# Graph attention over 8192 nodes: row parameters gathered from device memory, first tile's masks interleaved with landings, four low table groups on GpSimd

## The diff under test

Psi, gamma and tau are no longer made by selection matmuls and copies. Two transposes put them on a few partitions, ScalarE copies them out, SyncE writes three tables to device memory and broadcasts tau back; GpSimd gathers the four psi columns and gamma of a tile by five small indirect DMAs, for mixed tiles alone, and waits for them. The slot sort multiplies once instead of twice. ScalarE makes all high parts and has six scratch slots instead of two; the low parts of groups 0 to 3 are made by GpSimd (two instructions each) before it issues the first gathers, and VectorE makes no low part during the sort. Fewer low groups stand between and ahead of the first tile's masks. TensorE runs the pairs of plus tiles in a loop of their own. At the start, the table load of ScalarE stands ahead of the weight loads, and the second part's statistics ahead of the products with the attention vectors.

```diff
-    GAMMA_STEP = 5
+    SPARE = 4
+    BY_POOL = 4
+    GATHERED = 16 * (QUADS + 1)
...
-        quad_lo = sorting[:, 0:CH * P].rearrange("p (k i e) -> p k i e", i=P, e=PAIR)
-        row_hi = sorting[:, CH * P:CH * (P + TILES)].rearrange("p (k t e) -> p k t e", t=TILES, e=PAIR)
+        marked = sorting[:, 0:2 * CH * TILES].rearrange("p (k v t e) -> p k v t e", v=2, t=TILES, e=PAIR)
+        row_hi, quad_hi = marked[:, :, 0, :, :], marked[:, :, 1, :, :]
+
+        high32 = adj_ring[:, 2:QUADS, :].rearrange("p g j -> p (g j)").bitcast(F32)[:, 0:TB * FD]\
+            .rearrange("p (k f) -> p k f", k=TB)
+
+        psi_tbl = nc.dram_tensor("psi_tbl", [N * QUADS, 1], F32).ap()
+        gamma_tbl = nc.dram_tensor("gamma_tbl", [N, 1], F32).ap()
+        tau_tbl = nc.dram_tensor("tau_tbl", [QUADS, QN], F32).ap()
...
+        def slot_of_group(j):
+
+            o = j % (2 + SPARE) if j < 12 else j % 2
+            return scaled[:, o, :, :] if o < 2 else spare[:, o - 2, :, :]
+
+        SLOT_LAST = {j: j - 2 - SPARE for j in range(2 + SPARE, 12)} | {12: 6, 13: 7, 14: 12, 15: 13}
...
+            sp.wait_ge(s_staged, 3)
+            sp.dma_start(psi_tbl.rearrange("(g m r q) o -> m g (r q o)", g=QUADS, m=CH, q=QUADS),
+                         psi_t.rearrange("m (g r) q -> m g (r q)", g=QUADS)).then_inc(s_table, 16)
+            sp.dma_start(gamma_tbl.rearrange("(g m r) o -> m g (r o)", g=QUADS, m=CH),
+                         gamma_t.rearrange("m (g r) -> m g r", g=QUADS)).then_inc(s_table, 16)
+            sp.dma_start(tau_tbl.rearrange("g (m r) -> m g r", m=CH),
+                         tau_t.rearrange("m (g r) -> m g r", g=QUADS)).then_inc(s_table, 16)
+            sp.wait_ge(s_table, 48)
+            sp.wait_ge(s_adj[QUADS - 1], 16)
+            for q in range(QUADS):
+                sp.dma_start(tau[R * q:R * q + R, :], tau_tbl[q:q + 1, :].broadcast_to((R, QN))).then_inc(s_tau, 16)
...
+            for j in range(BY_POOL):
+                pool.wait_ge(s_hi, j + 1)
+                if j:
+                    pool.wait_ge(s_plow, j)
+                nc.gpsimd.tensor_scalar(high32, tables[:, PLUS, j * TB:j * TB + TB, HIGH, 0:FD], LOW_SCALE, None, ALU.mult)\
+                  .then_inc(s_phigh, 1)
+                pool.wait_ge(s_phigh, j + 1)
+                nc.gpsimd.tensor_tensor(tables[:, PLUS, j * TB:j * TB + TB, LOW, 0:FD], slot_of_group(j), high32,
+                                        ALU.subtract).then_inc(s_plow, 1)
+            pool.wait_ge(s_plow, BY_POOL)
...
+            def parameters(T, b, first=False):
+                with pool.If(mixed(T, lists)):
+                    gathered = pool.value_load(gathers[0:1, bass.ds(T, 1)], min_val=GATHERED, max_val=GATHERED * TILES)
+                    wait_alone(pool, s_table, 48)
+                    nc.gpsimd.tensor_copy(gamma_idx[:, b:b + 1], row_idx[:, bass.ds(T, 1)]).then_inc(s_gidx, 1)
+                    for g in range(QUADS):
+                        rows = adj_idx[:, g, T:T + 1] if first else adj_idx_now[:, b, g:g + 1]
+                        nc.gpsimd.indirect_dma_start(psi_in[:, b, g:g + 1], None, psi_tbl,
+                                                     bass.IndirectOffsetOnAxis(ap=rows, axis=0))\
+                          .then_inc(s_gather, 16)
+                    wait_alone(pool, s_gidx, T + 1)
+                    nc.gpsimd.indirect_dma_start(gamma_in[:, b:b + 1], None, gamma_tbl,
+                                                 bass.IndirectOffsetOnAxis(ap=gamma_idx[:, b:b + 1], axis=0))\
+                      .then_inc(s_gather, 16)
+                    wait_alone(pool, s_gather, gathered)
+                    pool.sem_inc(s_par, 1)
+                with pool.Else():
+                    pool.sem_inc(s_gidx, 1)
+                    pool.sem_inc(s_par, 1)
...
                     load_adj(T, b)
+                    parameters(T, b)
                     if with_x:
...
+            def x_group(j):
+                if j in SLOT_LAST and SLOT_LAST[j] < BY_POOL:
+                    act.wait_ge(s_plow, SLOT_LAST[j] + 1)
+                elif j in SLOT_LAST:
+                    act.wait_ge(s_low, SLOT_LAST[j] + 1 + CREDIT["s_low"])
+                scale(slot_of_group(j), PLUS, j * TB, j + 1)
+                if j == 12:
+                    act.wait_ge(s_low, 12 + CREDIT["s_low"])
+                high(slot_of_group(j), PLUS, j * TB)
 
...
             act.wait_ge(s_fac, 1)
-
-            def x_early(v):
-                scale(PLUS, v * 2, v * HG, 0, v * 2 + 1)
-                high(PLUS, v * HG, 0)
-                scale(PLUS, v * 2 + 1, v * HG + TB, 1, v * 2 + 2)
-
-            with act.Fori(0, GAMMA_STEP) as v:
-                x_early(v)
-            act.wait_ge(s_levels, 1)
-            act.wait_ge(s_slot, 2)
-            nc.scalar.activation(gamma[:, :], z[:, :], ACT.Exp, scale=-(1.0 - ALPHA)).then_inc(s_gam, 1)
-            with act.Fori(GAMMA_STEP, STEPS // 2) as v:
-                x_early(v)
-
-            act.wait_ge(s_bc, 1)
-            for q in range(QN // 512):
-                last = nc.scalar.activation(tau[:, 512 * q:512 * q + 512], bank[SPREAD[q]][:, :], ACT.Copy)
-            last.then_inc(s_tau, 1)
-
+            for j in range(10):
+                x_group(j)
+            act.wait_ge(s_grid, 1)
+            nc.scalar.activation(pair_of[:, 1, :], z, ACT.Exp, scale=-(1.0 - ALPHA)).then_inc(s_gamma, 1)
+            x_group(10)
+            act.wait_ge(s_turned, 1)
+            nc.scalar.activation(psi_t, bank[TURN_ROWS][0:CH, 0:P].rearrange("m (i q) -> m i q", q=1).broadcast_to((CH, P, QUADS)),
+                                 ACT.Copy).then_inc(s_staged, 1)
+            nc.scalar.activation(gamma_t, bank[TURN_ROWS][CH:2 * CH, 0:P], ACT.Copy).then_inc(s_staged, 1)
+            nc.scalar.activation(tau_t, bank[TURN_TAU][0:CH, 0:P], ACT.Copy).then_inc(s_staged, 1)
+            for j in range(11, STEPS):
...
-                nc.vector.tensor_scalar(quad_lo[:, some, :, :], is_lo[:, some, :, :], quad_row[:, :], None, ALU.mult)\
+                nc.vector.tensor_scalar(quad_hi[:, some, :, :], is_hi[:, some, :, :], quad_row[:, :], None, ALU.mult)\
...
             def plus_low(j):
-                if j % 2:
-                    dve.wait_ge(s_sca, j + 1)
-                    nc.vector.tensor_scalar(tables[:, PLUS, j * TB:(j + 1) * TB, HIGH, 0:FD], scaled[:, 1, :, :],
-                                            1.0 / LOW_SCALE, None, ALU.mult).then_inc(s_odd, 1)
-                table_low(PLUS, j * TB, j % 2, s_odd if j % 2 else s_hi, j // 2 + 1)
...
             for j in range(SORT):
                 rows_to_slots(j)
-                if j in (0, 2):
-                    plus_low(j // 2)
...
+            dve.wait_ge(s_plow, BY_POOL)
+            dve.sem_inc(s_low, BY_POOL)
+            for j in range(BY_POOL, BY_POOL + 3):
+                plus_low(j)
...
-                dve.wait_ge(s_psi, T + 1)
-                nc.vector.tensor_copy(psi_now[:, :], psi[:, :, bass.ds(T, 1)].rearrange("p g o -> p (g o)"))\
+                dve.wait_ge(s_par, T + 1)
+                nc.vector.tensor_copy(psi_now[:, :], psi_in[:, b, :]).then_inc(s_psi, 1)
+                nc.vector.tensor_copy(gamma[:, bass.ds(T, 1)], gamma_in[:, b:b + 1]).then_inc(s_psi, 1)
+                nc.vector.tensor_scalar(gamma_low[:, bass.ds(T, 1)], gamma_in[:, b:b + 1], 1.0 / LOW_SCALE, None, ALU.mult)\
                   .then_inc(s_psi, 1)
-                dve.wait_ge(s_psi, T + 2)
+                dve.wait_ge(s_psi, T * 3 + 3)
                 for c in (PLUS, MINUS):
...
                     make_masks(0, g, ONE_PLUS, PLUS)
-                    plus_low(10 + g)
                     turn(0, 0, g, ONE_PLUS, PLUS)
-                plus_low(14)
-                plus_low(15)
-                gammas()
-                dve.wait_ge(s_bc, 1)
-                dve.wait_ge(s_gl, 1)
-                dve.wait_ge(s_tau, 1)
+                    if g < QUADS - 1:
+                        plus_low(BY_POOL + 3 + g)
+                for j in range(BY_POOL + 6, STEPS):
+                    plus_low(j)
+                dve.wait_ge(s_table, 48)
                 tile_single(1, 1, 0, plus_sum)
+                dve.wait_ge(s_tau, 64)
...
-                        nc.tensor.matmul(bank[ROWS][:, 0:TILES], is_lo[:, k, :, e], row_hi[:, k, :, e],
-                                         start=k == 0 and e == 0, stop=False)
-                        last = nc.tensor.matmul(bank[ROWS][:, 0:TILES], quad_lo[:, k, :, e], is_hi[:, k, :, e],
-                                                start=False, stop=k == CH // PAIR - 1 and e == PAIR - 1)
+                        last = nc.tensor.matmul(bank[ROWS][:, 0:2 * TILES], is_lo[:, k, :, e], marked[:, k, :, :, e],
+                                                start=k == 0 and e == 0, stop=k == CH // PAIR - 1 and e == PAIR - 1)
...
-            def spread_slots(where, values):
-                for g in range(QUADS):
```

(145 more changed lines are left out.)

92 lines of the change are left out of this document (25 added, 67 removed).

## The computation

```python
def gnn(inp, adj, W1, b1, a1, a2, b2):          # inp 8192x256, adj 8192x8192 int32 (0 or 1)
    h = inp @ W1 + b1
    e = leaky_relu((h @ a1)[:, None] + (h @ a2)[None, :] + b2, 0.2)
    attention = softmax(where(adj > 0, e, -1e12), axis=1)
    return elu(attention @ h)

h = maximum(layernorm(x, axis=-1), 0.0)
x = x + gnn(h, adj, W1, b1, a1, a2, b2)
```

## Where the time went without the edit

| stretch, us | TensorE busy | VectorE busy | GpSimd busy | granted clock | DMA, GB/s |
|---|---|---|---|---|---|
| 12 to 83, projection | 70.72 | 56.37 | 45.43 | 0.98 | 94 |
| 92 to 108, sorting | 5.67 | 15.72 | 0.00 | 0.50 | 1 |
| 108 to 133, indices, first gathers | 15.20 | 19.75 | 7.60 | 0.66 | 169 |
| 133 to 176, first tile | 17.93 | 33.84 | 18.15 | 0.69 | 221 |
| 176 to 200 | 18.28 | 14.92 | 12.13 | 0.86 | 278 |
| 256 to 924, plus tiles | 668.00 | 471.64 | 457.46 | 1.00 | 317 |
| 962 to 1060, mixed tiles | 88.82 | 83.02 | 44.19 | 0.95 | 153 |
| 1060 to 1140 | 68.52 | 45.02 | 36.97 | 0.97 | 189 |

### Profiler output for the unedited kernel

How to read it: one execution, slowest core, us unless ns; L and a number is a source line. 1 busy time by engine, 2 the same in 40 slices (tenths; PEclk the granted TensorE clock), 3 DMA queues, 4 the chain that set the end, 5 groups by cost and what they waited for, 6 DMA issues and landing times.

```text
span 1139.9 us, 26148 instructions
## 1 busy us (share of the span) xinstructions
PE 1053.6 (92%) x9273; PEld 926.5 (81%) x9273; DVE 808.8 (71%) x1350; ACT 222.8 (20%) x529; POOL 681.1 (60%) x673
## 2 busy tenths in 40 slices
PE   7993456999999999999999999999999999799996
PEld 6873245888888888888888888888888888588885
DVE  7869786577777776666666666666666665799763
ACT  5764651222222200000000001010000000000101
POOL 5660355466666576676667666766666664435751
PEclk9995678999999999999999999999999999899999
DMA  9500478588888889888888888888888885234770
GB/s 213 105 0 1 149 260 299 213 314 316 314 313 315 298 323 336 319 321 314 316 316 321 313 320 313 315 314 320 319 328 303 334 301 210 95 137 136 291 288 21
DMA packets 52778, 294.57 MB, mean 258 GB/s; under 512 B 7056, under 2 KB 15888, under 8 KB 19984
## 3 DMA queue, kind: packets, MB, share of 16 engines
q0 software_dynamic: 43008, 285.24, 68.0%
q1 hardware_dynamic: 8896, 8.39, 3.6%
q10 hardware_dynamic: 848, 0.66, 0.2%
HBM read 285.87 MB, written 8.39 MB: 258 GB/s over the span
## 4 chain that ended last, share of the span: by engine, by line
PE 77%; DVE 11%; issue 7%; DMA 2%; DVEq 1%; ACT 1%; POOL 0%; ACTq 0%; SPq 0%; POOLq 0%
PE acc L1145 70%; PE acc L1070 5%; DVE work L831 2%; DMA adj_ring<-in_adj,adj_idx_now 2%; DVE work L834 2%; DVE work L826 1%; DVE work L861 1%; PE acc L1062 1%; DVE tables L743 1%; PE acc L1132 0%; DVE work L733 0%; DVE tables L790 0%; DMA tables<-in_x 0%; DVE tables L750 0%; POOL adj_ring L393 0%
## 5 line engine op out<-in xcount | busy, mean ns | idle before, releaser
L1145 PE MATMUL acc<-tables,work 128*128 128x257 f16 x8576 | 953.2, 275 | 43.7 <-DVE work L861 43.7
L1145 PEld LDWEIGHTS acc<-tables,work 128*128 128x128 fp8e4 x8576 | 842.9, 98 | 153.9 <-issue 45.4
L393 POOL DMA_INDIRECT adj_ring<-in_adj,adj_idx_now x248 | 346.2, 1396 | 225.4 <-issue 76.0
L834 DVE TENSOR_SCALAR work<-adj_ring 128x2048 fp8e4<-128x2048 int32 x244 | 330.8, 1379 | 65.6 <-issue 51.3
L861 DVE STREAM_TRANSPOSE work<-work 128x512 uint32<-128x512 uint32 x268 | 186.8, 699 | 142.0 <-PE acc L1145 142.0
L404 POOL DMA_INDIRECT out<-late,out_idx_now x64 | 156.6, 2446 | 124.4 <-DVE late L903 124.4
L543 ACT ACTIVATE late<-late,rden 128x256 f32<-128x256 f32 x64 | 32.5, 508 | 490.2 <-DVE late L891 490.2
L535 ACT ACTIVATE late<-acc 128x257 f32<-128x257 f32 x64 | 24.6, 384 | 355.9 <-PE acc L1145 355.7
L398 POOL DMA_INDIRECT late<-in_x,x_idx_now x64 | 63.0, 984 | 19.5 <-issue 18.9
L899 DVE SCALAR_TENSOR_TENSOR late<-late 128x256 f32<-128x256 f32 x64 | 27.3, 426 | 65.6 <-ACT late L544 65.6
L1070 PE MATMUL acc<-adj_ring 128*128 128x258 f32 x256 | 67.4, 388 | 0.0
(11 more groups left out here) (152 smaller groups left out, 409.2 us busy)
## 6 DMA issues: line engine op xcount, KB each, us to landing
tables<-in_x SPq DMA_DIRECT2D x24, 256.0 KB, 11.1
adj_ring<-in_adj,adj_idx_now POOLq DMA_INDIRECT x248, 8.6
tables<-in_x SPq DMA_DIRECT2D x12, 128.0 KB, 4.7
late<-in_x,x_idx_now POOLq DMA_INDIRECT x64, 8.3
out<-late,out_idx_now POOLq DMA_INDIRECT x64, 6.1
tables<-in_x SPq DMA_DIRECT2D x8, 64.0 KB, 3.9
adj_ring<-in_w ACTq DMA_DIRECT2D x1, 256.0 KB, 3.2
adj_ring<-in_a ACTq DMA_DIRECT2D x2, 128.0 KB, 4.0
```

Of the source, the lines that this page charges most:

```text
L393: nc.gpsimd.indirect_dma_start(adj_ring[:, g, :], None, adj_rows, bass.IndirectOffsetOnAxis(ap=rows, axis=0))\
L834: nc.vector.tensor_scalar(dst, src, 0, None, ALU.is_gt, saturate=False).then_inc(s_last, 1)
L1145: last = nc.tensor.matmul(acc[b][where][a][:, 0:FD], turned[:, slot_, m % PB, :, m // PB], tables[:, c, m, a, 0:FD], start=(m == 0), stop= ...
```

## Forecast, written ahead of the run

The prediction took TensorE to bound the kernel once the tiles flow, with waits around the change. It summed 1141.35 - 23.5 (front) + 13 (mixed tiles) to about 1130 us, between 1113 and 1147.

## On the chip

Change in run time: +0.71%.

The changed kernel takes 1147.82 us (median of 14 runs, 1145.35 to 1158.88) against 1141.41 us for the kernel before (median of 14, 1137.49 to 1146.91). The ratio of the mean times is 1.0071, 95% interval 1.0043 to 1.01 (that of the medians is 1.0056): slower, outside the range that was forecast. The times of the changed kernel fall into two groups with nothing between them, ten from 1145.35 to 1149.79 us and four from 1156.95 to 1158.88 us; those of the kernel before do not. The profiled execution (1147.5 us, span 1145.8 us) is of the lower group.

The account below looks back on a forecast made before the run.

Parts of the forecast that it names:

- 23.5 us gained at the front: Start of the kernel up to TensorE's third pass: earlier indices and masks save 23.5 us ahead of a TensorE-bound stretch.
- the first gathers near 113 us: Start of the kernel: indices ready 5 us earlier, GpSimd's low groups take it back, so first gathers go out as before.
- the first pass near 131: TensorE's first pass: starts near 131 us instead of 153.56, as the first tile's masks follow landings near 129 us.
- GpSimd's four low groups: GpSimd ahead of the first gathers: two operations on 1028 columns take 4 to 5 us, about 18 us for four groups.
- The forecast's slower side, 1150 us: Whole kernel: GpSimd's operations take twice as long beside VectorE, gathers 15 us later, only 8 us gained; slower had chance 0.19.
- its 17 us at the mixed tiles: Mixed tiles in the slower case: they cost 17 us instead of the 13 us of the main forecast.
- The third pass near 174 us: TensorE's third pass: starts near 174 us against 197.51 if the gaps between first passes stay, 23 us gained.
- The separate loop: TensorE's own loop for plus tiles: brings nothing, and may cost 1 or 2 us when it changes loops.
- The gathers behind the slices, 13 us: Second and third mixed tiles: five small gathers behind the last slice delay each by 6.5 us, 13 us lost.
- The sum: Whole kernel: 1141.35 - 23.5 + 13 = about 1130 us, with nothing further counted for the loops.

Follow-up runs that it names:

- the short skip: The changed kernel with TensorE's second loop begun at its block 6 instead of 0; 1143.72 us, ratio 0.9999 to the kernel before.
- the four runs with three edits: The changed kernel with all low parts on VectorE, small gathers ahead of the slices, second loop begun at block 6; 1127.69 us, ratio 0.9865.

## Review

### Why the prediction was wrong

The forecast was 1130 us, faster; measured were 1147.82 us, slower by 0.71% in the mean (0.43% to 1%).

**The main cause.** Three additions of the change cost more than the rest of it gains. With all three taken out of the changed kernel (VectorE makes GpSimd's four low parts, the small gathers stand ahead of the adjacency's slices, TensorE's second loop steps over one empty block instead of seven) it took 1127.69 us, 20.1 us less, and 1.35% less than the kernel before. GpSimd's low parts cost about 7 us. The place of the gathers cost TensorE 10.9 us between the first and the third mixed tile, of which 9.4 came back. The changeover between the two loops cost 12.7 us, of which the six empty blocks were 4.15; against it stands what the separate loop gained at the front. The times were taken in different sessions, in which the kernel before differed by 2 us, so such differences are good to about 2 us.

**The term that missed: 23.5 us gained at the front, with the first gathers near 113 us and the first pass near 131.** GpSimd's four low groups were put at about 18 us. The forecast's own row, 727 ns for 256 columns, gives 2.9 us for 1028 columns and 23 us for the eight instructions; measured were 22.8 us (91.06 to 113.89). What was left out altogether is that VectorE's sort runs beside them: three of its four rounds took 5.8 instead of 2.9 us, and it began some 4 us later, with small instructions held too (a cast of 64 columns took 2.24 us instead of 0.19). The sort ended at 117.0 us, the first gather went out at 122.83 us instead of 113.87, and the first pass began at 143.2 us. With the four low parts back on VectorE the first gather went out at 112.28 us, the first pass began at 136.6, and the kernel took 1139.7 us in the middle of its lower group against 1147.3. The forecast's slower side, 1150 us, named such a clash, but as GpSimd's instructions taking twice as long; it was VectorE's that did. That its time lies near the measured one is luck, as its 17 us at the mixed tiles were 10.9. The last instruction of a sort round (one input, 1024 columns) took 2.58 us instead of 0.48 and ended 0.3 us after GpSimd's subtraction beside it. The Trainium skill, SBUF — State Buffer, section SBUF: two separate sides, states that the port pair that VectorE and GpSimd share is an exclusive lock, held for the whole instruction. For that instruction the trace agrees. For a two-input one on 1024 columns it does not: 0.68 us, its usual time, wholly within GpSimd's one-input multiplication. Beside the same multiplication the two-input one on 2048 columns took 2.07 us instead of 1.21.

**The third pass near 174 us: too early, and the lead came from another source.** At the end of the plus pairs the changed kernel led by 19.1 us. But the separate loop alone, put into the kernel before, ended them at 943.5 us against 940.2: all else at the front was worth 3.3 us beside it. With the single loop put back into the changed kernel the lead over the kernel before was 9.0 us, in an execution that started 1.9 us late. So the reordering gained 3 to 11 us of its 23.5. The first pass came 10.35 us earlier, but the second tile's masks began at 156.02 us against 157.44, since in VectorE's program order they still stand behind the last low parts, the last of which ended at 156.1 us in the changed kernel and at 156.5 before. ScalarE was late with them: it stood 10.37 us before group 12's high part, which waits until group 11's low part frees the scratch slots that lie in its place.

**The separate loop: both halves wrong, the net near the forecast by luck.** The prediction held that it "brings nothing, as it had no gaps between plus tiles, and may cost 1 or 2 us". Put alone into the kernel before, it let 56 plus passes run in 790.83 us instead of 805.75, 14.9 us gained. Of these 10.6 us are the waits of 4.92 and 5.72 us ahead of the second and third pass. They belonged to the single loop's first round, though the profile named VectorE's transposes; the rest is the lower clock behind them (granted 0.69 to 0.74, and 1.00 without the waits). The trace before could have told: the second tile's last transpose ended at 165.3 us and TensorE's first pass at 170.6, yet the second pass began at 175.50; the third tile's last transpose ended at 178.5 us and the second pass at 191.8, yet the third began at 197.51. In the changed kernel, the changeover at the end of the plus pairs cost 10.7 us of idle time (12.59 against 1.92) and 2.05 us of a slower pass, and in some executions some 9 us more. The two nearly cancel. Alone in the kernel before, its time was 1141.79 us against 1143.32, no measurable difference, with four of ten runs 8 us above the others; the changed kernel took 1144.91 us with the single loop put back, and 1147.3 in the middle of its lower group with the separate one. Why TensorE stands at these places is argued from instruction packets in the idle stretches, and no run shows it.

**The gathers behind the slices, 13 us: right in mechanism, 10.9 us in size.** VectorE stood 6.36 and 6.73 us at the second and third mixed tile, and TensorE needed 71.2 us from the first mixed tile to the third against 60.3. With the gathers ahead of the slices it needed 61.8. That the first mixed tile loses nothing was right as well: it waited 8.36 us for its parameters, but its first transpose had to wait for TensorE's pass until 969.27 us.

**The sum.** In the two profiled executions the changed kernel leads by 19.1 us at the end of the plus pairs, where 23.5 were forecast. It loses 12.8 at the changeover, where nothing was in the sum, 10.9 at the mixed tiles, where 13 were, and 2.5 us between the third mixed tile and the last two tiles, 2.1 of it as slower passes (58.59 against 56.48 us). So it is 7.0 us behind there, and 5.9 us by the spans. The upper group, four of 14 runs some 10 us above the rest, adds about 3 us to the mean and with it to the ratio.

### What to carry to other kernels

When work moves to GpSimd, price what VectorE does in the same microseconds, not only GpSimd's own length: here eight GpSimd instructions of 22.8 us stretched three rounds of a sort from 2.9 to 5.8 us each and began it 4 us later, and the indices everything waited for came later. A transfer that is small but awaited belongs ahead of the large ones in issue order; five gathers of four bytes a row cost 10.9 us behind 4 MB, and 1.5 us ahead of them. Where a wait's named releaser had ended microseconds earlier, look at the waiting engine's own loops, and when a loop is split, count both the wait at its first return and the one at the changeover.

### What the runs showed that was not expected

- TensorE stood, with its masks ready, at two kinds of place in its program: 5.84 us at the first return to the top of the single loop, 12.59 us between the two loops, 8.44 us when six empty blocks fewer lay between, and 22.00 us in one profiled execution.
- Two groups of times, 9 to 10 us apart, appeared in four of four kernels whose second loop begins at block 0 (4 of 14, 5 of 10, 4 of 10 and 4 of 10 runs), and in neither the kernel with one loop nor that with the short skip (ten runs each), nor in the four runs with three edits. The one upper-group execution that was profiled stood 9.4 us longer at the changeover than the changed kernel's did, about the distance between the groups; that this holds for the others is not shown, and why one execution takes it and the next does not is open.
- A VectorE instruction on 1024 float16 columns took 2.58 us instead of 0.48 beside a two-input GpSimd instruction, while a two-input VectorE instruction of 0.68 us ran at full speed beside a GpSimd instruction with one input. Which pairs clash is not settled: beside that same kind of GpSimd instruction the two-input one on 2048 columns took 2.07 us instead of 1.21.
